# Where the projections, layer norms and bias additions stand in a sixteen-step pipelined transformer block

**Profile.** One profiled execution on the slowest core, in us unless ns is written; L12 is line 12 of the kernel. 1 busy time (PEld: TensorE's weight loads), 2 busy tenths in 40 slices (PEclk: granted clock), 3 DMA queues, 4 the chain that ended last, 5 costly groups with the idle time before them and its releaser, 6 DMA issues.

```text
span 3133.9 us, 65706 instructions
## 1 busy us (share of the span) xinstructions
PE 2698.6 (86%) x16476; PEld 1987.7 (63%) x16476; DVE 2177.1 (69%) x4384; ACT 2340.6 (75%) x7930; POOL 2246.2 (72%) x4582
## 2 busy tenths in 40 slices
PE   2568898988889998888899888989888899988887
PEld 2345666766666676666666666667666666766666
DVE  3477777777777777777777777777777777777752
ACT  0468777888777788877788877778887777888762
POOL 0478787777777777777777777877777777777751
PEclk9778999999999999999999999999999999999999
DMA  2233333333333332333333333333333333323311
GB/s 86 43 69 62 75 66 71 71 65 74 66 71 67 74 72 62 73 65 74 65 75 67 68 64 75 65 71 71 65 74 66 70 67 73 72 63 72 65 38 27
DMA packets 617875, 209.88 MB, mean 67 GB/s; under 512 B 548304, under 2 KB 617296, under 8 KB 617296
## 3 DMA queue, kind: packets, MB, share of 16 engines
q1 hardware_dynamic: 617552, 207.06, 31.1%
HBM read 55.99 MB, written 16.78 MB: 23 GB/s over the span
## 4 chain that ended last, share of the span: by engine, by line
PE 44%; ACT 21%; POOL 15%; issue 9%; DVE 4%; DMA 4%; SPq 2%; POOLq 0%; DVEq 0%; ACTq 0%
PE L L450 25%; ACT ex L595 12%; POOL pn L950 12%; PE L L471 11%; ACT L595 4%; DMA xin<-in_x 3%; PE S L531 3%; PE L L442 2%; PE O L547 2%; ACT gelu L623 1%; POOL rstd L964 1%; DVE bn L873 1%; ACT L623 1%; ACT hq_hi L610 1%; SPq L373 1%
## 5 line engine op out<-in xcount | busy, mean ns | idle before, releaser
L950 POOL TENSOR_SCALAR pn<-ex,inv_total,inv_delta 128x128 uint8<-128x128 f32 x4096 | 1855.7, 472 | 685.7 <-DVE inv_total L781 685.5
L595 ACT ACTIVATE ex<-S,shift 128x128 f32<-128x128 f32 x4096 | 1285.0, 395 | 392.2 <-POOL pn L950 381.6
L749 DVE TENSOR_REDUCE negmax<-S 128x8 f32<-128x1024 f32 x512 | 621.3, 1214 | 32.4 <-PE S L531 31.1
L595 ACT ACTIVATION_READ_ACCUMULATOR ex<-S,shift 128x1 f32 x2176 | 497.7, 229 | 0.0
L471 PE MATMUL L<-w,y 128*128 128x256 f32 x2048 | 463.6, 379 | 2.2 <-DVE xb L847 1.0
L450 PE MATMUL L<-hf_hi,w_hi 128*128 128x512 f32 x1024 | 436.8, 427 | 1.5 <-DVE hf_lo L806 1.5
L471 PE MATMUL L<-wo,o 128*128 128x256 f32 x1024 | 317.4, 437 | 120.9 <-ACT o L602 119.8
L471 PEld LDWEIGHTS L<-w,y 128*128 128x128 f32 x2048 | 381.6, 190 | 53.5 <-DVE xb L847 1.8
L450 PE MATMUL L<-hf_lo,w_hi 128*128 128x512 f32 x1024 | 405.2, 396 | 0.0
L450 PE MATMUL L<-hf_hi,w_lo 128*128 128x512 f32 x1024 | 404.5, 395 | 0.0
L547 PE MATMUL O<-pt,vp 128*32 128x128 f16 x4096 | 225.4, 234 | 139.5 <-DMA pt<-pn 139.3
(11 more groups left out here) (100 smaller groups left out, 4367.4 us busy)
## 6 DMA issues: line engine op xcount, KB each, us to landing
xin<-in_x SPq DMA_DIRECT2D x32, 512.0 KB, 3.9
xr<-in_x SPq DMA_DIRECT2D x32, 512.0 KB, 3.6
xin<-in_ctx SPq DMA_DIRECT2D x32, 512.0 KB, 3.7
out<-xb SPq DMA_DIRECT2D x64, 256.0 KB, 2.2
pt<-pn SPq DMA_TRANSPOSE x512, 3.1
ex<-in_ff_w SPq DMA_DIRECT2D x2, 1024.0 KB
w<-in_ff_w SPq DMA_DIRECT2D x1, 1024.0 KB, 7.6
ex<-in_a_wq SPq DMA_DIRECT2D x2, 256.0 KB
```

The lines of the kernel that those rows point to most:

```text
L595: last = act.activation(ex[:, r, h * P:(h + 1) * P], S[:, 2 * r + q, (h % 4) * P:(h % 4 + 1) * P], ACT.Exp, bias=shift[:, r, h:h + 1], sca ...
L749: dve.tensor_reduce(negmax[:, r, :], heads(S[:, 2 * r:2 * r + 2, :].rearrange("p a n -> p (a n)")), AX.X, ALU.max, negate=True).then_inc(m ...
L950: last = pool.tensor_scalar(low[:, h, :, 0], ex[:, r, h * P:(h + 1) * P], inv_total[:, r, h:h + 1], inv_delta[:, 4 * att + 3:4 * att + 4], ...
```

**Timings so far.**

| | before |
|---|---|
| time, median of 3 runs (range) | 3134.2 us (3133.53 to 3135.39) |
| profiled execution: time, span | 3135.66 us, 3133.9 us |
| mean granted TensorE clock | 0.918 |
| TensorE matmul (PE) busy | 2698.6 us (86%) |
| TensorE weight load (PEld) busy | 1987.7 us (63%) |
| VectorE (DVE) busy | 2177.1 us (69%) |
| ScalarE (ACT) busy | 2340.6 us (75%) |
| GpSimd (POOL) busy | 2246.2 us (72%) |

**Computes.**

```python
def _fq(x, delta, zp, n_bits):            # 8-bit fake quantisation
    xi = _round_ste(x / delta) + zp
    xq = jnp.clip(xi, 0.0, 2.0 ** n_bits - 1.0)
    return (xq - zp) * delta

def _attn(x, ctx, wq, wk, wv, wo, bo, dq, dk, dv, dw):
    ...
    sim = jnp.einsum('bhid,bhjd->bhij', _fq(q, dq, 128.0, 8), _fq(k, dk, 128.0, 8)) * SCALE
    attn = jax.nn.softmax(sim, axis=-1)
    out = jnp.einsum('bhij,bhjd->bhid', _fq(attn, dw, 0.0, 8), _fq(v, dv, 128.0, 8))
    out = out.transpose(0, 2, 1, 3).reshape(b, n, D)
    return out @ wo + bo

h1 = _ln(x, ln1_g, ln1_b)
x = _attn(h1, h1, a1_wq, a1_wk, a1_wv, a1_wo, a1_bo, ...) + x
h2 = _ln(x, ln2_g, ln2_b)
x = _attn(h2, context, a2_wq, a2_wk, a2_wv, a2_wo, a2_bo, ...) + x
h3 = _ln(x, ln3_g, ln3_b)
hg = h3 @ ff_w1 + ff_b1
a, g = jnp.split(hg, 2, axis=-1)
x = a * jax.nn.gelu(g, approximate=False) @ ff_w2 + ff_b2 + x
```

**Modification.** The table `JOBS` is laid out anew, and with it one entry of `group_of` and the steps at which the stores, the load of the context, the statistics, the normalisations of the three layer norms and the three bias additions stand. Layer norms 2 and 3 are written to tiles of their own (`h2`, `h3`), so that the bias additions that read `xa` and `x2` no longer have to come before them. `ACT_SUMS` (in how many of a step's two halves ScalarE makes the sums) has the same total.

```diff
-ACT_SUMS = (2, 2, 2, 1, 1, 1, 0, 1, 0, 1, 0, 1, 0, 1, 2, 2)
+ACT_SUMS = (2, 2, 2, 2, 1, 1, 1, 0, 1, 0, 1, 0, 1, 0, 1, 2)
 JOBS = [
-    [("ctxT", 0), ("ctxT", 1), ("down", 2), ("wo2", 2)],
-    [("k2", 0), ("down", 3)],
-    [("k2", 1), ("v2", 0), ("wo2", 3)],
-    [("v2", 1)],
-    [("ln2T", 0), ("ln2T", 1), ("wo1", 0)],
-    [("ln3T", 0), ("ln3T", 1), ("q2", 0), ("q2", 1)],
-    [("gate", 0), ("gate", 1)],
-    [("wo1", 1), ("up", 0), ("up", 1), ("ln1T", 0), ("ln1T", 1)],
-    [("q1", 0), ("gate", 2), ("gate", 3)],
-    [("wo1", 2), ("up", 2), ("up", 3)],
-    [("q1", 1), ("gate", 4), ("gate", 5)],
-    [("wo1", 3), ("up", 4), ("up", 5)],
-    [("k1", 0), ("gate", 6), ("gate", 7)],
-    [("up", 6), ("up", 7), ("k1", 1)],
-    [("v1", 0), ("down", 0), ("wo2", 0)],
-    [("v1", 1), ("down", 1), ("wo2", 1)],
+    [("ctxT", 0), ("ctxT", 1), ("down", 1)],
+    [("k2", 0), ("wo2", 2)],
+    [("k2", 1), ("v2", 0)],
+    [("v2", 1), ("wo2", 3)],
+    [("ln2T", 0), ("ln2T", 1), ("down", 2)],
+    [("q2", 0), ("q2", 1), ("wo1", 0)],
+    [("ln3T", 0), ("ln3T", 1), ("down", 3)],
+    [("wo1", 1), ("gate", 0), ("gate", 1)],
+    [("up", 0), ("up", 1), ("ln1T", 0), ("ln1T", 1)],
+    [("wo1", 2), ("gate", 2), ("gate", 3), ("q1", 0)],
+    [("up", 2), ("up", 3), ("q1", 1)],
+    [("wo1", 3), ("gate", 4), ("gate", 5)],
+    [("up", 4), ("up", 5), ("k1", 0)],
+    [("k1", 1), ("gate", 6), ("gate", 7)],
+    [("up", 6), ("up", 7), ("v1", 0), ("wo2", 0)],
+    [("v1", 1), ("wo2", 1), ("down", 0)],
 ]
...
     if kind == "down":
-        return -2 if arg < 2 else -3
+        return -2 if arg < 1 else -3
...
+        h2 = sb("h2", [P, GS, D], F32)
+        h3 = sb("h3", [P, GS, D], F32)
...
# SyncE
-                    if t == 1 and it.earlier().has(-2):
-                        store(it.earlier(), i - 3, 0)
...
                     if t == 3 and it.has(-3):
+                        store(it, i - 3, 0)
+                    if t == 8 and it.has(-3):
                         store(it, i - 3, 1)
-                    if t == 8 and it.has(0):
+                    if t == 10 and it.has(0):
...
# ScalarE
-                if t == 3 and it.has(-1):
-
-                    act.wait_ge(xb2_done, i)
-                    ln_norm(1, xa, i - 1)
-                if t == 2 and it.has(1):
-                    ln_norm(0, xin, i + 1)
-                if t == 4 and it.has(-2):
-
-                    act.wait_ge(xb3_done, i - 1)
-                    ln_norm(2, x2, i - 2)
+                if t == 2 and it.has(-1):
+                    ln_norm(1, h2, xa, i - 1)
+                if t == 5 and it.has(-2):
+                    ln_norm(2, h3, x2, i - 2)
+                if t == 6 and it.has(1):
+                    ln_norm(0, xin, xin, i + 1)
...
# VectorE
-                if t == 2 and it.has(-2):
+                if t == 3 and it.has(-2):
                     wait_x2(dve, it)
                     ln_stats(it, 2, x2, i - 2)
-                if t == 1 and it.has(1):
+                if t == 4 and it.has(1):
                     dve.wait_ge(x_in, (i + 2) * 16)
                     ln_stats(it, 0, xin, i + 1)
...
# GpSimd
-                    if t == 0 and it.has(0):
-                        pool.wait_ge(xr_in, (i + 1) * 16)
-                        with_bias(xr, xr, 0).then_inc(xb1_done, 1)
                     if b1.has_duo(t1):
                         normalise(b1, t1)
                     if t == 1 and it.has(-1):
                         ln_rstd(it, 1, i - 1)
-                    if t == 1 and it.has(1):
-                        ln_rstd(it, 0, i + 1)
-                    if t == 2 and it.has(-1):
-
+                    if t == 4 and it.has(-2):
+                        ln_rstd(it, 2, i - 2)
+                    if t == 4 and it.has(-1):
+
+                        wait_all_before(pool, it)
                         if it.has(-2):
                             wait_x2(pool, it)
-                        else:
-                            wait_all_before(pool, it)
                         with_bias(xb2, xa, 1).then_inc(xb2_done, 1)
-                    if t == 3 and it.has(-2):
-                        ln_rstd(it, 2, i - 2)
+                    if t == 5 and it.has(1):
+                        ln_rstd(it, 0, i + 1)
+                    if t == 12 and it.has(-2):
 
                         wait_x2(pool, it)
                         pool.wait_ge(out_done, (i - 2) * 32 + 16)
                         with_bias(xb3, x2, 2).then_inc(xb3_done, 1)
+                    if t == 15 and it.has(1):
+                        pool.wait_ge(xr_in, (i + 2) * 16)
+                        with_bias(xr, xr, 0).then_inc(xb1_done, 1)
```

More of the change, by code:

```diff
@@ L358, in store @@
             def store(it, g, s):
-                wait_emptied(sp, it, "down", 2 * s)
+                wait_emptied(sp, it.earlier() if s == 0 else it, "down", 2 * s)
                 sp.sem_inc(sp_waited, 1)
@@ L493, in job @@
                     pe.wait_ge(norm_x[1], i)
-                    transposes(it, kind, arg, xa)
+                    transposes(it, kind, arg, h2)
                 elif kind == "ln3T":
                     pe.wait_ge(norm_x[2], i - 1)
-                    transposes(it, kind, arg, x2)
+                    transposes(it, kind, arg, h3)
                 elif kind in ("q1", "k1", "q2", "k2"):
@@ L507, in job @@
                 elif kind == "down":
-                    if arg < 2:
+                    if arg == 0:
                         wait_emptied(pe, it, "up", FB - 2)
@@ L624, in job, with ln_norm @@
                                    bias=ff_bias[:, FB + arg:FB + arg + 1]).then_inc(emptied[bank], 1)
-            def ln_norm(st, x, g):
+            def ln_norm(st, dst, x, g):
                 act.wait_ge(rstd_done[st], g + 1)
                 for s in range(GS):
-                    last = act.activation(x[:, s, :], x[:, s, :], ACT.Identity, scale=rstd[:, st, s:s + 1],
+                    last = act.activation(dst[:, s, :], x[:, s, :], ACT.Identity, scale=rstd[:, st, s:s + 1],
                                           bias=offset[:, st, s:s + 1])
@@ L831, in job @@
                     dve.wait_ge(xb1_done, g + 1)
+                    if arg == 0 and it.has(-1):
+                        dve.wait_ge(xb2_done, i)
                     dve.tensor_tensor(xa[:, arg, :], L[bank][:, 0:D], xr[:, arg, :], ALU.add).then_inc(emptied[bank], 1)
@@ L835, in job @@
                     dve.wait_ge(xb2_done, g + 1)
+                    if arg == 0 and it.has(-2):
+                        dve.wait_ge(xb3_done, i - 1)
                     dve.tensor_tensor(x2[:, arg, :], L[bank][:, 0:D], xb2[:, arg, :], ALU.add).then_inc(emptied[bank], 1)
```

**Outcome.** The edit saved 0.5% of the run time.

| | before | after |
|---|---|---|
| time, median of 5 runs | 3134.2 us (3133.53 to 3136.61) | 3121.31 us |
| four of the five runs of after | | 3115.6 to 3123.59 us |
| ratio, with its 95% interval | | 0.995 (0.9938 to 0.9962) |
| profiled execution: time, span | 3135.66, 3133.9 us | 3117.04, 3115.2 us |
| mean granted TensorE clock | 0.918 | 0.957 |

The change makes the kernel 0.5% faster; 6.7% was forecast. The fifth run of after took 3352.24 us at a clock of 0.751, against 0.952 to 0.957 in the others, and is left out of the ratio. The turn of the loop has hardly moved: the answer to the earlier trace rows gives (1718.6 - 1350.1)/4 = 92.1 us, where it was 92.2.

What follows compares the result with a forecast made beforehand. No engine was taken to bound the whole turn: GpSimd filled the early steps, TensorE gate and up. About 4.7 us from two additions plus 1.8 from clock and waits, 6.5 per turn, times 32, gave 208 us: 2925 us, range 2820 to 3050.

Steps and rivals of the forecast that it cites:

- The forecast of 2925 us from 6.5 us per turn: Whole loop: of nearly 12 us TensorE time lost per turn in early steps, 6.5 gained, times 32 turns, 208 us.
- GpSimd has room at their new places: Later steps: GpSimd, busy only 3.19 of 6 us with gate and up, can take the moved bias addition and statistics chain.
- jobs of TensorE where it was idle: Early steps: the new table puts TensorE jobs into its idle time; nearly 12 us per turn were counted as lost there.
- The cause read from the timeline: Early steps: bias addition xb takes GpSimd 2.34 us ahead of a 3.98 us normalisation; TensorE's probabilities product waits 3.91 us.
- The bias additions as the main term, 4.7 us: Early steps: taking two of three bias additions of 2.34 us off GpSimd there gains about 4.7 us per turn.
- Waits and clock, 1.8 us: Per turn: the output projection's wait for its operand goes and denser work lessens low clock, together 1.8 us gained.
- The way to the other side: TensorE's order: down projections hold back next scores by 2 us in about one step per turn; about 3200 us; slower: 0.09.

**Why the prediction was wrong.**

Early steps are steps 0 to 6 of a turn, late ones steps 7 to 15; all lengths are means of 25 turns. In an even step TensorE makes scores at the start and, behind its first jobs, a second time for the step after the next; these second scores wait for the exponentials of the step.

**The main cause.** The new table puts a third job (transposes, a q, a k or a v projection) behind the second scores in steps 8, 10, 12 and 14. TensorE works in program order, so that job starts only after the exponentials of its step. With nothing but that job moved ahead of the second scores the changed kernel took 2928.08 us instead of 3121.31, and its late steps 46.4 us instead of 52.7. In steps 10 and 12 the job closes a ring. ScalarE works in program order too: it evicts the q or k projection before it makes the exponentials of the next step; then come a table load, two GELUs, a second load and the exponentials on which the next second scores wait. A pair of steps became a round trip of 11.24 us, where it had been 9.94 us; in the chain of work that ended last TensorE has 2.0 us of it (5.3 before) and ScalarE nearly all the rest. Steps 10 to 13 took 20.9 us before, 23.2 after, and 19.9 with the job moved ahead. In step 14 the job is a v projection, which VectorE evicts; there TensorE stands idle for 1.6 us ahead of it and has a low clock right behind, and the move brought steps 14 and 15 from 11.7 to 9.1 us. Of the loss, 2.8 us lie in step 7, which now has the first two gates; the move did not touch them.

**The forecast of 2925 us from 6.5 us per turn.** The early steps did become 7.3 us shorter (46.5 to 39.2 us). The step that failed is the silent one, that the late steps would stay as they were: they went from 45.7 to 52.7 us. Of these 7.0 us TensorE's idle time is 3.8, low clock 1.4, and 1.8 are its work that has come over from the early steps; so only some 5.3 us of the early gain were idle time and low clock won back, where 6.5 were forecast. That the kernel with the third job moved ahead takes 2928.08 us, nearly what was forecast for the change itself, is luck: the terms of the sum were not what they were taken for, as follows.

**"GpSimd has room at their new places", "jobs of TensorE where it was idle".** Both are true of busy times, and both miss the point: in the late steps that grew longer no engine ran out of time. Of their 52.7 us TensorE was busy for 47.0 (before 43.8 of 45.7), ScalarE for 41.5 and GpSimd for 34.9. In steps 10 to 13 TensorE and ScalarE waited for each other in a ring.

**The cause read from the timeline.** It was misread. The prediction has the product of the probabilities wait 3.91 us, up to 1552.66 us, because a bias addition of 2.34 us (1549.17 to 1551.51) stands ahead of the next normalisation. But the load that ended this wait was issued at 1549.57 us, before that addition ended, and brought the normalisation ahead of it. That one had begun late because two statistics chains of the layer norms kept GpSimd from 1540.74 to 1545.33 us.

```profile
1540.74 0.23 POOL L961 TENSOR_SCALAR neg_mean<-mv 128x4 f32<-128x4 f32 x1
...
1544.97 0.36 POOL L966 TENSOR_TENSOR offset<-neg_mean,rstd 128x4 f32<-128x4 f32 x1
1545.32 3.89 POOL L950 TENSOR_SCALAR pn<-ex,inv_total,inv_delta 128x128 uint8<-128x128 f32 x8
...
1549.57 1.23 SPq L373 DMA_TRANSPOSE pt<-pn  x1
```

**The bias additions as the main term, 4.7 us.** Mis-sized. With two additions of GpSimd put back into the early steps of the kernel with the third job moved ahead, its turn rose by 1.5 us (2974.23 us against 2928.08). Moved alone, on the old table, the additions and layer norms made the kernel slower (3214.11 us): the early steps came to 47.1 us (46.5 before), and TensorE's wait for the operand of the output projections rose from 120.9 to 192.3 us in all. A GpSimd that is busy 17.69 of 18 us, as it was in the early steps before, was not the bound; it was one of several in series.

**Waits and clock, 1.8 us.** Too small for the early steps: the time that TensorE lost there to the low clock alone fell from 4.4 to 1.3 us per turn (over the whole turn from 4.4 to 2.7, since part of the low clock came back in step 15). The wait for the operand of output projections went from 120.9 us to 0.6 us, which is 3.8 us per turn, but TensorE's idle time in the early steps fell by 2.3 us only, so other waits took a part of its place. No run took the places of the output projections by themselves, so what they gave, and what the rest of the table gave, stays open.

**The way to the other side.** I had down projections hold back the scores, for 3200 us. What held them back were the q and k projections, by way of ScalarE.

**What did not hold.** Three more readings of mine failed. That the gates' matmuls are the end of TensorE's part: with the gates ahead of the output projection the changed kernel took 3126.74 us. That VectorE's late additions hold back the normalisation: with the inverse of the sums ahead of them it took 3122.41 us. That the turn is held at 92.1 us by the clock: with one output projection made twice the kernel before took 3171.02 us, and with an up projection made twice as well 3233.42 us.

**The table loads.** With the GELU left out, and so all loads in the loop, the changed kernel took 2921.06 us; with the loads kept and the third job moved ahead it took 2928.08 us, and the chain of a pair of late steps then holds TensorE's work alone. So the loads cost while ScalarE closes the ring; what they still cost with the third job ahead no run shows. The Trainium skill (ScalarE: Activation LUTs, What ACT_TABLE_LOAD costs) gives about 1283 ns for a load and about 1380 ns of drain with it. The trace agrees on the first: the list of ScalarE's instructions of after has

```profile
L625 ACT ACT_TABLE_LOAD x125 | 160.4, 1283 | 2.2
L597 ACT ACT_TABLE_LOAD x124 | 159.1, 1283 | 2.7 <-POOL pn L952 0.4
```

and shows no drain, with 2.2 and 2.7 us of idle time ahead of all of them; in the chain of a pair of late steps a load at 1593.49 us ended at 1594.77 and the next exponential began at 1594.79.

**What to carry to other kernels.**

When work is spread more evenly over the steps of a pipeline of in-order engines, follow one job through all the streams it passes: what it stands behind on the producer, and what stands behind its eviction on the consumer. Work that is put behind an instruction which waits for another engine turns into a round trip if that engine, too, has to pass it first; and even if not, the engine idles ahead of work that it could have done. Here the same jobs in another order were worth 193 us of 3121 on the new table, and nothing on the old one (3135.28 us). Busy shares showed where there was room; that a ring of waits had closed was seen only in the chain of the late steps, read before and after.

**What the runs showed of the hardware that was not expected.**

With an output projection of 1.02 us (its four matmul records in the timeline) made twice, the turn of the kernel before grew by 1.1 us and that of the changed kernel with the third job moved ahead (2928.08 us) by 1.3 us. With an up projection as well the first grew by 3.1 us, where the work is about 2.5 us by its records (2.99 us for two projections of this form).

In the kernel before with the third job of the even steps (there mostly a gate) moved ahead of the second scores (3135.28 us), the turns mostly alternated between some 91.0 and 93.1 us, with the clock at 1.2 GHz once in the shorter turn and twice in the longer one, at a mean of 92.2 us: turns of one loop need not be alike where the clock falls in each, and the mean over several is what counts.
